# Moving the last of the dBu products of a selective scan from VectorE to GpSimd

**Profiler page.** One profiled execution on the slowest core, in us unless ns is written; L12 is line 12 of the kernel. 1 busy time (PEld: TensorE's weight loads), 2 busy tenths in 40 slices (PEclk: granted clock), 3 DMA queues, 4 the chain that ended last, 5 costly groups with the idle time before them and its releaser, 6 DMA issues.

```text
span 2111.4 us, 37048 instructions; the slowest of 8 cores (2081.1 to 2111.4 us)
## 1 busy us (share of the span) xinstructions
PE 1610.1 (76%) x8410; PEld 704.3 (33%) x8410; DVE 1629.4 (77%) x1836; ACT 1267.7 (60%) x2120; POOL 1631.5 (77%) x1487
## 2 busy tenths in 40 slices
PE   3526887799689878897889768877898768666675
PEld 1212333343233333342434223423343323323232
DVE  3348799898989799999899999797998879790000
ACT  3644667466756776686667645675677656562332
POOL 3657887687968797878778876797888978895785
PEclk9758999999889989999999979998999989889898
DMA  8778966777786877554755456668867778747887
GB/s 207 163 131 179 208 184 175 189 171 176 177 207 172 200 193 243 171 188 149 232 182 155 150 160 210 143 165 228 178 190 172 177 187 214 153 98 143 151 120 135
DMA packets 183877, 370.58 MB, mean 176 GB/s; under 512 B 29225, under 2 KB 47785, under 8 KB 182377
## 3 DMA queue, kind: packets, MB, share of 16 engines
q1 hardware_dynamic: 118464, 240.66, 37.3%
q0 software_dynamic: 53296, 113.91, 31.6%
q10 hardware_dynamic: 11904, 13.63, 1.9%
HBM read 438.62 MB, written 119.34 MB: 264 GB/s over the span
## 4 chain that ended last, share of the span: by engine, by line
DMA 23%; issue 21%; DVE 19%; PE 15%; POOL 12%; ACT 7%; DVEq 1%; SPq 1%; POOLq 0%; ACTq 0%
DVE h L1132 13%; DMA out<-xtok,xf 9%; POOL dbu L1440 7%; PE pG L1607 5%; DMA ring<-wsb 4%; DMA out<-ost 4%; ACT pA L939 3%; PE pG L1698 2%; PE pG L1737 2%; PE pG L1708 2%; DMA xtok<-lst,ridx 2%; PE pG L1674 2%; DMA wsb<-wst 1%; ACT tt L950 1%; POOL w1s L1553 1%
## 5 line engine op out<-in xcount | busy, mean ns | idle before, releaser
L1440 POOL TENSOR_TENSOR dbu<-rep,brep 128x512 bf16<-128x512 bf16 x960 | 1124.3, 1218 | 233.9 <-DVE h L1132 218.8
L1132 DVE TENSOR_TENSOR_SCAN h<-pA,state,dbu 128x512 bf16<-128x512 f32 x768 | 945.6, 1265 | 84.2 <-POOL dbu L1440 70.3
L939 ACT ACTIVATE pA<-rep,acol 128x512 f32<-128x512 bf16 x1024 | 702.5, 689 | 494.3 <-DVE h L1132 490.2
L1607 PE MATMUL pG<-xnT,ring 128*128 128x512 bf16 x1536 | 389.7, 403 | 81.9 <-DMA ring<-wsb 62.9
L1737 PE MATMUL pG<-w1s,xn 128*128 128x512 bf16 x1136 | 297.3, 416 | 100.7 <-DMA w1s<-w2b,xf 53.7
L1132 DVE TENSOR_TENSOR_SCAN h<-pA,dbu 128x512 bf16<-128x512 f32 x256 | 301.5, 1206 | 38.0 <-POOL dbu L1440 34.5
L1607 PEld LDWEIGHTS pG<-xnT,ring 128*128 128x128 bf16 x1536 | 148.3, 102 | 281.6 <-issue 144.0
L1600 PE MATMUL pY<-h,csel 128*32 128x512 bf16 x1024 | 106.9, 406 | 147.8 <-DVE h L1132 146.2
L950 ACT ACTIVATE tt<-pG 128x512 f32<-128x512 f32 x256 | 148.6, 583 | 87.4 <-PE pG L1613 51.8
L1737 PEld LDWEIGHTS pG<-w1s,xn 128*128 128x128 bf16 x1136 | 112.9, 105 | 259.6 <-issue 165.1
L1091 ACT ACTIVATE xtok<-pG,xf 128x512 f32<-128x512 f32 x142 | 96.7, 681 | 157.7 <-PE pG L1737 123.6
(11 more groups left out here) (143 smaller groups left out, 1777.7 us busy)
## 6 DMA issues: line engine op xcount, KB each, us to landing
rep<-dud SPq DMA_DIRECT2D x256, 256.0 KB, 6.2
ring<-wsb SPq DMA_DIRECT2D x256, 256.0 KB, 5.3
brep<-bd SPq DMA_DIRECT2D x64, 512.0 KB, 7.6
xtok<-x SPq DMA_DIRECT2D x32, 512.0 KB, 7.9
w2b<-w POOLq DMA_DIRECT2D x32, 512.0 KB, 9.2
ost<-x SPq DMA_DIRECT2D x40, 256.0 KB, 6.5
out<-ost SPq DMA_DIRECT2D x40, 256.0 KB, 6.0
dud<-du SPq DMA_DIRECT2D x64, 128.0 KB, 2.5
```

The lines of the kernel that those rows point to most:

```text
L939: sc.activation(pA[:, k % R_DA, :], rep[:, rr % R_REP, 0, :], AF.Exp, scale=acol[:, col:col + 1]).then_inc(S.s_exp, 1)
L1132: v.tensor_tensor_scan(h[:, k % R_H, :], pA[:, k % R_DA, :], dbu[:, k % R_DB, :], 0.0 if c % 4 == 0 else state[:, si:si + 1], ALU.mult, AL ...
L1440: g.tensor_tensor(dbu[:, k % R_DB, :], rep[:, rr % R_REP, 1, :], brep[:, n % 2, ng, :], ALU.mult).then_inc(S.s_dbu, 1)
L1607: ins = t.matmul(bank, lhs[:, 128 * kc:128 * (kc + 1)], xnT[:, c % 2, :, kc, :], start=(kc == 0), stop=(kc == 7))
```

**Old kernel.**

| | before |
|---|---|
| time, median of 3 runs | 2125.23 us (2114.17 to 2129.18) |
| profiled execution: its own time, span of its slowest core | 2112.94 us, 2111.4 us |
| busy of that core: TensorE, VectorE, ScalarE, GpSimd | 76%, 77%, 60%, 77% |
| scan steps on VectorE | 1024, the first at 95.6 us, the last ends at about 1905 us |
| dBu products on GpSimd, on VectorE | 960, 64 |

**Reference program.**

```python
# scan branch: D=1024 channels, 16 states, 8 groups, length 2048
u, v   = split(xn @ in_proj_w.T + in_proj_b)
delta  = softplus(u @ delta_proj_w.T)
A      = -exp(a_log)                                   # (1024, 16)
Bmat   = (u @ b_proj_w.T + b_proj_b).reshape(Bsz, L, 8, 16)
u_conv = silu(causal_conv(u, conv_w, conv_b))
dA     = exp(delta[..., None] * A)
dBu    = (delta * u_conv)[..., None] * repeat(Bmat)    # the product of this case
h      = dA * h + dBu                                  # step by step over the sequence
y      = einsum('bdn,dn->bd', h, c_param) * silu(v)
# FFN branch: shared expert, and 2 of 8 routed experts for each token
shared = swiglu(xn @ w_shared_in) @ w_shared_out
routed = sum over e of wdense[:, e] * (swiglu(xn @ w1_shared) @ w2[e])
out    = x + y + shared + routed
```

**Change tried.**

`V_FIRST` is the first scan step from which every sixth product is VectorE's. It was the start of chunk 5; it is now the number of steps, so VectorE makes none, and the 64 products of chunks 5 to 7 that were its own are GpSimd's, each at its place in the order (issued in slot k-3, ahead of the other work of that slot). Nothing else differs: the count of instructions, the buffers and the plan of all else are the same, and the waits on VectorE's products become waits on GpSimd's.

```diff
 V_EVERY = 6
-V_FIRST = 128 * 5
+V_FIRST = NSCAN
```

**Predicted.** The prediction took GpSimd to have little room in chunks 5 to 7: 16 us more over three stretches at 96% busy, plus a few for waits and the stretch before 1300 us, taken as 20 us, giving 2145 us, range 2114 to 2182.

**Outcome.** Slower: a run takes 1.2% more time than it did.

The changed kernel took 2152.76 us, median of 4 runs (2139.7 to 2177.76), beside 2121.9 us for the kernel before in the same comparison. The ratio is 1.0119, 95% interval 1.007 to 1.0168: about 25 us slower. A second comparison, made later with fresh runs of both kernels, gave 1.0109 (1.004 to 1.0179). The medians are over all runs, but the ratios, and the mean spans further down, leave out runs in which the cores of one die had a lower granted clock and took longer (0.85 for 0.90 in the run of 2177.76 us).

What follows compares the result with a forecast made beforehand.

Steps and rivals of the forecast that it cites:

- VectorE's 88.7 us: Chunks 5 to 7: busy time of the 63 products VectorE loses, mostly waiting for GpSimd; removing them gives GpSimd little back.
- GpSimd would get 72 us: Chunks 5 to 7: 64 more products on GpSimd at 1.12 us each, 72 us more, with little room for them.
- GpSimd could be 96% busy: Three 200 us stretches in chunks 5 to 7: filled to 96%, they take 202, 214 and 200 us, 16 us more together.
- a few for waits and for the 100 us before: Waits that stay for DMAs, and the stretch before 1300 us, add a few us to the 16 us.
- The other side: Chunks 5 to 7: VectorE sets the pace, GpSimd's idle time takes all products; end about 2100 us; faster by over 1%: 0.09.

**Why the prediction was right, and which of its terms were off.**

**The main cause.** In the last three chunks GpSimd, more than VectorE, sets the pace, and 64 more products of about 1.1 us on it lengthen them by more than VectorE's relief takes off. The stretch here is the time from the last scan of chunk 4 to the last scan of chunk 7, as a mean of the eight cores of one profiled execution. With nobody making these products it took 692.7 us; with VectorE making them 707.3; with GpSimd making them 732.8 (727.6 in a second execution). So the products cost 14.6 us on VectorE and 35 to 40 us on GpSimd, and the change costs the difference, 20 to 25.5 us, by which the whole kernel got slower (1.2% and 1.1% of some 2120 us). Two executions of one kernel lay 5 us apart, so these figures are that rough; by the mean span of the eight cores over 3 to 12 runs of each kernel the products cost 8.0 us on VectorE and 32.8 us on GpSimd, and the change 24.8 us. With half the columns of each product on GpSimd, and the same instructions in the same order, the stretch took 711.7 us, about halfway.

**That VectorE's 88.7 us would return little: right.** The prediction held that most of the length of VectorE's products was waiting for GpSimd. VectorE lost 77 us of busy time in the stretch (625.2 to 547.8 us, mean of eight cores), and its scans' waiting for products grew from 58.1 to 152.6 us: most of the time freed became waiting. What came back when VectorE's products were left out and nobody made them was 14.6 us of the stretch and 8.0 us of the mean span. The forecast had no term for this.

**That GpSimd would get 72 us: nearly right.** Its busy time in the stretch rose by 67.1 us. Two things make the difference. With VectorE's products left out and nobody making them GpSimd's busy time fell by 2.3 us (578.8 to 576.5), though the median of its own products hardly moved (1157 ns, and 1155 ns in the changed kernel). And from there the 64 products added 69.4 us, 1.08 us each; products beside an indirect DMA overlap it in the records, which may be why they add less than their length.

**That GpSimd could be 96% busy: too high, and offset by another miss.** The forecast added up GpSimd's busy time and the 0.17 us before each indirect DMA, 194, 205 and 192 us in the three windows of 200 us from 1300 us on, and let GpSimd be 96% full with it: 16 us more there, and 20 us with a few for waits and for the 100 us before. Counted in the same way over the same scan steps (those from 102 us into the stretch on, mean of eight cores), GpSimd was 88% full in the kernel before and 93 and 94% in two executions of the changed one, and those steps took 28 and 22 us more, not 16. The first 100 us of the stretch, for which the forecast put some of its few us, took 2 us less: GpSimd's idle time there took in all their products. The two misses offset each other, so it is in part luck that the sum, 20 us, lies so near to the 20 to 25.5 us measured.

GpSimd's waits do not all go when it is loaded. In the changed kernel it still waited 31 us of the stretch for earlier stores and scatters to land (34 before, means of eight cores), and 18 us for scans (36 before). Its busy time alone was 82% of the stretch before, 88% after (645.9 of 732.8 us), and 91% with the 64 products made twice (717.9 of 785.5 us). Of 67.1 us added, 41.6 us were taken by idle time (128.5 to 86.9 us) where the forecast had 52, and 25.5 us by the stretch.

**The other side, an end near 2100 us because the scan sets the pace: wrong.** It wanted a third of the 88.7 us that VectorE's products were busy on the path, 30 us, and GpSimd's idle time taking all. It was 8 to 15 us, and GpSimd's idle time took 41.6 of 67.1 us.

**TensorE's clock** does not carry it: its mean over the stretch, on the slowest core, was 0.91 of full speed before and 0.87 after, but 0.89 in the kernel where nobody makes the products, whose stretch is the shortest. Nor is the order of GpSimd's work the main cause: with its products issued two or four slots ahead in place of three the stretch took 730.8 and 728.0 us. A small part is not ruled out: the mean span was 27.2, 24.8 and 20.1 us above the kernel before with two, three and four slots, so four may give some 5 of the 25 us back.

What stays open: the price of VectorE's products was read with GpSimd as loaded as before; beside the heavier GpSimd it wasn't tried. The step from 35 to 40 us, to 53 to 58 us for about the same amount of added work (69 us for the 64, then 72 us for the 64 again) includes a short wait for the first product of each pair, which was not taken apart.

**What to carry to other kernels.**

When two engines hand tiles to each other through a short ring, price a moved operation on both sides by taking it away from both once; its busy time says neither price (here 83 us of VectorE's busy time were worth 8 to 15 us, 69 us of GpSimd's 33 to 40). GpSimd, which also waits in order for DMAs, did not fill up: its busy time was 88% of the stretch with the 64 products and 91% with them made twice, and their price rose with it. So don't count on the idle time of such an engine to take work in for nothing. And in this kernel VectorE, at 83% to 91% busy, could keep the work, as most of what it spent on these products cost the kernel nothing.

**What the hardware showed that was not expected.**

VectorE's product of two bf16 tiles in SBUF took 391 ns at its shortest and 4704 ns at its longest (median 1128), in the kernel before; on another core the longest was 5279 ns. GpSimd's product of the same shape stayed at a median of 1157 ns and started every 1.11 us in a row. Rows of the kernel before, instructions in order of time, GpSimd then VectorE; two products of VectorE:

```profile
1662.10 1.62 POOL L1567 DMA_INDIRECT out<-xtok,xf  x1 [0.17 <-issue]
...
1662.70 0.42 DVE L1145 TENSOR_TENSOR dbu<-rep,brep 128x512 bf16<-128x512 bf16 x1
...
1649.96 1.62 POOL L1567 DMA_INDIRECT out<-xtok,xf  x1 [0.17 <-issue]
1651.06 1.71 POOL L1492 TENSOR_TENSOR du<-du,dlt 128x512 bf16<-128x512 bf16 x1
1652.93 1.00 POOL L1545 DMA_INDIRECT hrow<-hid,xf  x1 [0.17 <-issue]
...
1650.79 2.27 DVE L1145 TENSOR_TENSOR dbu<-rep,brep 128x512 bf16<-128x512 bf16 x1
```

The first ran while GpSimd issued a DMA and took 0.42 us. Of the 512 such products of VectorE on the eight cores, the 109 that overlap no elementwise instruction of GpSimd in the records took 0.39 to 0.44 us, and the 50 that overlap three or more took 1.81 to 5.28 us. The second started at 1650.79 beside a GpSimd product that ended at 1652.77, and ended at 1653.06, 0.29 us behind it. The one of 4.07 us that began at 1684.09 lay beside three GpSimd products in a row, until 1687.31, and ended at 1688.16. The Trainium skill, SBUF — State Buffer, section "SBUF: two separate sides", says that a VectorE operation with two SBUF inputs and a GpSimd operation that reads SBUF contend for one port pair, held by whichever starts first for its whole instruction. The trace agrees that the wait is a whole one, 2.27 and 4.07 us in place of 0.42; it adds that VectorE's product could stay out over three GpSimd products, not one. Who started first it does not bear out for the pair above: VectorE's product is recorded at 1650.79, 0.27 us ahead of GpSimd's at 1651.06, and yet waited; spans on GpSimd are rough. So an operation that takes 0.4 us alone kept VectorE busy for 1.4 us on the mean, which is the reason to move it, and moving it still lost.
